# Causal masks of a four-layer attention kernel: step rows in the stacked operands and 32 by 32 corner matmuls

### What does this kernel compute?

```python
# layer 2; layer 4 is alike, with another rotation and other projections
q = _apply_rotary(q, rope)
k = _apply_rotary(k, rope)
scores = jnp.einsum('bhqd,bhkd->bhqk', q, k) * scale
causal_mask = jnp.triu(jnp.ones((Tx, Tx), dtype=bool), 1)
scores = jnp.where(causal_mask, -jnp.inf, scores)
attn = jax.nn.softmax(scores, axis=-1)
out = jnp.einsum('bhqk,bhkd->bhqd', attn, v)
```

### What does the change do?

The mask of a diagonal block is split into blocks of 32. Whether a key lies in a later block of 32 than the query is now told by seven rows of the contraction, partitions 96 to 102: query row r is -1e30 in blocks 0 to r and 0 in the later ones, key row r is 0 in blocks 0 to r and 1 in the later ones, with blocks counted over all 256 tokens. The rows are built once, by VectorE in layer 1, kept in DRAM, and placed by DMA in the three stacks at the start of a layer: query and key rows in layer 2, zeros in the query rows in layer 3, query rows again in layer 4. What is left of the mask, the 32 by 32 triangles on the diagonal, is added after the scores of a tile by corner matmuls, four to a bank, each with 32 columns of the identity as weights and 32 partitions of the bank as output. Per causal batch 32 mask matmuls of 256 columns go, and 96 corner matmuls come in, 64 of them of 64 columns (banks of two heads) and 32 of 128 columns (banks of four heads). ScalarE, which turned all of the bf16 constants from float32 in one instruction, now spreads the corners of the two masks into four copies side by side with eight small ones, and copies the identity with a ninth.

```diff
+ROW_STEP, STEPS, STEP = 96, 7, 32
+STEP_ROWS = slice(ROW_STEP, ROW_STEP + STEPS)
+STEPS_AT = 8
...
+            def step_rows(m, t):
+                if l == 0 and m == STEPS_AT + 1:
+                    sp.wait_ge(steps_built, 4)
+                    for i in range(2):
+                        half = B.steps[i][:, :, :]
+                        for h in (0, H // 2):
+                            sp.dma_start(dram.steps[i][:, h:h + H // 2, :], half).then_inc(steps_saved, DMA)
+                if l == 0 or m >= STACKS:
+                    return
+                need(sp, L.steps_placed, DMA * (2 if l == 1 else 1) * m)
+                if l == 2:
+                    sp.dma_start(B.QS[t][STEP_ROWS, :, :], B.QS[t][ROW_STEP + 8:ROW_STEP + 8 + STEPS, :, :]).then_inc(L.steps_placed, DMA)
+                else:
+                    sp.wait_ge(steps_saved, 4 * DMA)
+                    sp.dma_start(B.QS[t][STEP_ROWS, :, :], dram.steps[0]).then_inc(L.steps_placed, DMA)
+                if l == 1:
+                    sp.dma_start(B.KS[t][STEP_ROWS, :, :], dram.steps[1]).then_inc(L.steps_placed, DMA)
...
+            def corners(tile, width, first, mask):
+                per_bank = BANK // width
+                for bank in range(TILE // BANK):
+                    part = tile[:, bank * BANK:(bank + 1) * BANK].rearrange("p (h k) -> p h k", k=width)
+                    for i in range(P // STEP):
+                        at = slice(i * STEP, (i + 1) * STEP)
+                        t = mm(part[at, :, first + i * STEP:first + (i + 1) * STEP], identb[:, at],
+                               cb(mask)[:, 0:per_bank * STEP].rearrange("p (h k) -> p h k", k=STEP),
+                               start=False, stop=True, loose=True)
+                return t
...
             def stage_m(m, q, s, k):
                 if k == 0:
                     pe.wait_ge(L.stacked[q], SLOTS * DMA * (m + 2 - q))
+                    if l > 0 and m < STACKS:
+                        pe.wait_ge(L.steps_placed, DMA * (2 if l == 1 else 1) * (m + 1))
...
-                    if L.causal and i % per_bank == 0:
-                        diag = tile[:, at:at + BANK].rearrange("p (h k) -> p h k", k=keys)[:, :, keys - P:keys]
-                        for j in range(0, per_bank, 2):
-                            mm(diag[:, j:j + 2, :], identb, cb("maskM").rearrange("p (h k) -> p h k", k=P),
-                               start=j == 0, stop=False, loose=True)
                     t = mm(tile[:, at:at + keys], B.QS[s][0:KM, h0 + i, b * P:(b + 1) * P],
-                           B.KS[s][0:KM, h0 + i, 0:keys], start=not L.causal, stop=True, loose=L.causal)
+                           B.KS[s][0:KM, h0 + i, 0:keys], start=not L.causal or at % BANK == 0, stop=True, loose=L.causal)
+                if L.causal:
+                    t = corners(tile, keys, keys - P, "maskM")
...
             def stage_e(n, p, s, k):
-                    if L.causal and i % per_bank == 0:
-                        diag = tile[:, at:at + BANK].rearrange("p (h k) -> p h k", k=queries)[:, :, 0:P]
-                        for j in range(0, per_bank, 2):
-                            mm(diag[:, j:j + 2, :], identb, cb("maskE").rearrange("p (h k) -> p h k", k=P),
-                               start=j == 0, stop=False, loose=True)
                     t = mm(tile[:, at:at + queries], B.KS[s][0:KE, h, b * P:(b + 1) * P],
-                           B.QS[s][0:KE, h, q0:q0 + queries], start=not L.causal, stop=True, loose=L.causal)
+                           B.QS[s][0:KE, h, q0:q0 + queries], start=not L.causal or at % BANK == 0, stop=True, loose=L.causal)
+                if L.causal:
+                    t = corners(tile, queries, 0, "maskE")
...
 -                    act.activation(constb[:, :], B.staged, ACT.Copy).then_inc(constb_ready, 1)
+                    for name in ("maskM", "maskE"):
+                        a = CONSTB[name][0]
+                        for i in range(P // STEP):
+                            at = slice(i * STEP, (i + 1) * STEP)
+                            corner = B.staged[at, a + i * STEP:a + (i + 1) * STEP].unsqueeze(1).to_broadcast([STEP, 4, STEP])
+                            act.activation(constb[at, a:a + 4 * STEP].rearrange("p (h k) -> p h k", k=STEP), corner, ACT.Copy)
+                    act.activation(constb[:, 0:P], B.staged[:, 0:P], ACT.Copy).then_inc(constb_ready, 1)
...
+            def late(m, p, s):
+                if m == 0:
+                    prepare()
+                if m == STEPS_AT:
+                    for i, (low, high) in enumerate(((MASKED, 0.0), (0.0, 1.0))):
+                        dve.memset(B.steps[i][:, :, :], low).then_inc(steps_built, 1)
+                        dve.wait_ge(steps_built, 2 * i + 1)
+                        for r in range(STEPS):
+                            t = dve.memset(B.steps[i][0:r + 1, :, (r + 1) * STEP:(r + 2) * STEP], high)
+                        t.then_inc(steps_built, 1)
```

More of the change, by code:

```diff
@@ L297, in build @@
         B.wsel = sb("wsel", [P, 2, EXP3])
+        halves = B.rt[:, :, :].rearrange("p a t -> p (a t)").bitcast(BF16).rearrange("p (h t) -> p h t", t=S)
+        B.steps = [halves[32:32 + STEPS, :, :], halves[96:96 + STEPS, :, :]]
         B.mixT, B.x1T = B.sg[:, 0, S:2 * S], B.sg[:, 1, 0:S]
@@ L313, in build @@
         ks_cleared = sem("ks_cleared")
+        steps_built, steps_saved = sem("steps_built"), sem("steps_saved")
         constb_ready = sem("constb_ready")
@@ L349, in build @@
             L.prepared = sem(q + "prepared")
+            L.steps_placed = sem(q + "steps_placed")
             if l > 0:
@@ L390, in build @@
         dram.x, dram.w, dram.ints, dram.out = x_in_dram, weights_dram, ints_dram, out_dram
+        dram.steps = nc.dram_tensor("steps", [2, STEPS, H, S], BF16).ap()
         dram.const, dram.constb = const_dram, constb_dram
-        sync_program(nc, block, B, layer_state, read, dram, const, w_sb, xres, consts_loaded, constb_loaded, w_loaded, cleared, ks_cleared)
+        sync_program(nc, block, B, layer_state, read, dram, const, w_sb, xres, consts_loaded, constb_loaded, w_loaded, cleared, ks_cleared, steps_built, steps_saved)
         tensor_program(nc, block, B, layer_state, ring, ring_at, tile_full, tile_read, pOZ, pY, c, ident, identb, cb, consts_loaded, constb_ready, w_loaded, read)
         scalar_program(nc, block, B, layer_state, full, read, dram, xres, pOZ, w_loaded, constb, constb_loaded, constb_ready, cleared)
-        vector_program(nc, block, B, layer_state, full, read, c, w_loaded, consts_loaded, ks_cleared)
+        vector_program(nc, block, B, layer_state, full, read, c, w_loaded, consts_loaded, ks_cleared, steps_built)
         gpsimd_program(nc, block, B, layer_state, read, c, consts_loaded, cleared, w_loaded)
@@ L403, in slot_rows, with sync_program @@
     return slice(first, first + 4 * HD, 4)
-def sync_program(nc, block, B, layer_state, read, dram, const, w_sb, xres, consts_loaded, constb_loaded, w_loaded, cleared, ks_cleared):
+def sync_program(nc, block, B, layer_state, read, dram, const, w_sb, xres, consts_loaded, constb_loaded, w_loaded, cleared, ks_cleared, steps_built, steps_saved):
     @block.sync
@@ L439, in stack @@
                 passed(sp, L, m - 3, lambda K, i: (K.pv_done, K.TE * (i + 1)))
+                step_rows(m, t)
                 sp.wait_ge(L.hi_ready, m + 1)
@@ L557, in stage_m @@
                     pe.wait_ge(L.stacked[q], SLOTS * DMA * (m + 2 - q))
+                    if l > 0 and m < STACKS:
+                        pe.wait_ge(L.steps_placed, DMA * (2 if l == 1 else 1) * (m + 1))
                 b, h0, heads, keys = m_tiles(L.causal)[k]
                 tile, filled = take(m, "M", k)
-                per_bank = BANK // keys
                 for i in range(heads):
                     at = i * keys
-                    if L.causal and i % per_bank == 0:
-                        diag = tile[:, at:at + BANK].rearrange("p (h k) -> p h k", k=keys)[:, :, keys - P:keys]
-                        for j in range(0, per_bank, 2):
-                            mm(diag[:, j:j + 2, :], identb, cb("maskM").rearrange("p (h k) -> p h k", k=P),
-                               start=j == 0, stop=False, loose=True)
                     t = mm(tile[:, at:at + keys], B.QS[s][0:KM, h0 + i, b * P:(b + 1) * P],
-                           B.KS[s][0:KM, h0 + i, 0:keys], start=not L.causal, stop=True, loose=L.causal)
+                           B.KS[s][0:KM, h0 + i, 0:keys], start=not L.causal or at % BANK == 0, stop=True, loose=L.causal)
+                if L.causal:
+                    t = corners(tile, keys, keys - P, "maskM")
                 t.then_inc(filled, 1)
@@ L587, in stage_e @@
                 tile, filled = take(n, "E", k)
-                per_bank = BANK // queries
                 for i, h in enumerate(heads):
                     at = i * queries
-                    if L.causal and i % per_bank == 0:
```

(15 more changed lines are left out.)

### Where does the old version spend its time?

How to read it: one execution, slowest core, us unless ns; L and a number is a source line. 1 busy time by engine, 2 the same in 40 slices (tenths; PEclk the granted TensorE clock), 3 DMA queues, 4 the chain that set the end, 5 groups by cost and what they waited for, 6 DMA issues and landing times.

```text
span 3692.8 us, 77072 instructions
## 1 busy us (share of the span) xinstructions
PE 3349.8 (91%) x28932; PEld 2417.0 (65%) x28932; DVE 2720.0 (74%) x5482; ACT 1940.5 (53%) x3235; POOL 1376.8 (37%) x1674
## 2 busy tenths in 40 slices
PE   4888888888889999998899999999999999999998
PEld 2555555555567777776677677777777767777776
DVE  7888888888856666665767777777677667777775
ACT  2555555555555555554344444444444446566665
POOL 8999999999721121211111111111111112222221
PEclk7999999999999999999999999999999999999999
DMA  2111111111123322222111111111111112222221
GB/s 90 47 49 49 49 49 49 49 49 49 47 58 92 91 68 66 70 70 57 42 44 51 44 44 44 34 36 46 33 37 45 33 36 69 76 72 73 75 71 48
DMA packets 370130, 203.00 MB, mean 55 GB/s; under 512 B 26976, under 2 KB 367072, under 8 KB 369632
## 3 DMA queue, kind: packets, MB, share of 16 engines
q1 hardware_dynamic: 347232, 181.29, 17.8%
q10 hardware_dynamic: 22528, 16.79, 1.6%
HBM read 28.10 MB, written 16.78 MB: 12 GB/s over the span
## 4 chain that ended last, share of the span: by engine, by line
PE 71%; ACT 11%; DVE 11%; issue 5%; POOL 0%; SPq 0%; ACTq 0%; DMA 0%; DVEq 0%; POOLq 0%
PE ring L524 52%; PE pOZ L524 10%; PE pY L524 6%; ACT prob L862 5%; DVE nm L1118 4%; PE ring L624 2%; ACT wsel L924 2%; ACT g L924 2%; DVE rt L1023 1%; DVE g L1220 1%; DVE tok L1061 1%; ACT sg L913 1%; DVE rt L1019 1%; ACT L862 1%; PE ring L538 1%
## 5 line engine op out<-in xcount | busy, mean ns | idle before, releaser
L1118 DVE TENSOR_REDUCE nm<-ring 128x4 f32<-128x1024 f32 (+1 forms) x896 | 1088.2, 1218 | 318.0 <-PE ring L524 301.3
L862 ACT ACTIVATE prob<-ring 128x1024 f32<-128x1024 f32 x896 | 909.8, 1028 | 570.8 <-PE ring L524 560.6
L524 PE MATMUL ring<-KS,QS 126*128 126x256 bf16 x4096 | 595.8, 260 | 59.1 <-DVE nm L1118 28.3
L524 PE MATMUL ring<-QS,KS 128*128 128x256 bf16 (+1 forms) x4096 | 590.1, 260 | 38.0 <-ACT prob L862 19.5
L524 PE MATMUL ring<-xnT,w_even 128*128 128x256 f32 x2176 | 538.2, 389 | 15.9 <-DVE g L1220 12.9
L524 PE MATMUL pOZ<-prob,V 128*32 128x256 f32 (+1 forms) x8192 | 508.6, 359 | 44.6 <-ACT prob L862 40.9
L524 PE MATMUL ring<-constb_sb 128*128 128x256 bf16 x2048 | 479.0, 274 | 27.1 <-DVE nm L1118 14.2
L524 PEld LDWEIGHTS ring<-KS,QS 126*128 126x128 bf16 x4096 | 361.4, 98 | 202.5 <-issue 54.0
L524 PEld LDWEIGHTS ring<-QS,KS 128*128 128x128 bf16 x4096 | 358.3, 98 | 181.5 <-issue 71.1
L524 PEld LDWEIGHTS ring<-xnT,w_even 128*128 128x128 f32 x2176 | 392.6, 191 | 100.6 <-DVE g L1220 25.1
L1325 POOL TENSOR_SCALAR ve<-mv 128x2 f32<-128x2 f32 x128 | 29.1, 228 | 985.3 <-issue 985.1
(11 more groups left out here) (175 smaller groups left out, 5185.8 us busy)
## 6 DMA issues: line engine op xcount, KB each, us to landing
QS<-parts SPq DMA_DIRECT2D x1152, 64.0 KB
KS<-parts SPq DMA_DIRECT2D x1152, 64.0 KB
xres<-xo SPq DMA_DIRECT2D x96, 128.0 KB, 1.9
x<-xres ACTq DMA_DIRECT2D x96, 128.0 KB, 2.1
x<-x_dram ACTq DMA_DIRECT2D x32, 128.0 KB, 2.1
QS<-nmT SPq DMA_DIRECT2D x256, 8.0 KB, 1.8
out_dram<-xo SPq DMA_DIRECT2D x32, 128.0 KB, 2.0
w_even<-w_dram SPq DMA_DIRECT2D x4, 505.0 KB, 3.6
```

Source lines behind the costliest of these rows:

```text
L524: return pe.matmul(out, lhsT, rhs, start=start, stop=stop, skip_group_check=loose)
L862: act.activation(B.prob[:, k % PROBS, :], tile[:, :], ACT.Exp, scale=SCALE).then_inc(done, 1)
L1118: dve.tensor_reduce(B.nm[:, b, h0:h0 + heads], tile[:, :].rearrange("p (h k) -> p h k", k=keys), AX.X, ALU.max, negate=True).then_inc(done, 1)
```

### What were the times without the change?

| | before |
|---|---|
| time of the profiled execution | 3694.95 us |
| span of the profile | 3692.8 us |
| TensorE matmuls busy | 3349.8 us (91%), 28932 records |
| VectorE busy | 2720.0 us (74%) |
| ScalarE busy | 1940.5 us (53%) |
| GpSimd busy | 1376.8 us (37%) |
| mask matmuls, 128x256 from `constb_sb` | x2048, union of their records 479.0 us, 274 ns each from start to end |
| VectorE's fill of one `KS` stack, 128x2048 f32 | 1.76 us |
| VectorE busy, 150 to 820 us (layer 1) | 590.0 of 670 us |
| granted clock, mean | 0.988 |

### What happened to the run time?

Run time went down by 0.73%.

The changed kernel takes 3668.28 us (median of four executions, 3663.16 to 3670.32) against 3694.57 us for the kernel before in the same comparison: ratio 0.9927, interval 0.9915 to 0.9938. It is faster by 26 us, half of the 54 us that were forecast, and inside the range.

A forecast was written before the change was run, and what follows sets the result against it. TensorE was taken to set the pace in the causal layers. From 3695 us, 64 us saved over 64 batches and 10 us added for the step rows gave 3641 us, with a range from 3575 to 3715 us.

The forecast's parts named there:

- What bounds the causal layers: In the two causal layers TensorE sets the pace, busy 631 of 680 and 523 of 550 us; VectorE and ScalarE have idle time.
- What goes: In each causal batch 32 mask matmuls of 256 columns go, 0.12 or 0.11 us each, about 3.5 us.
- What comes: In each causal batch 96 corner matmuls are added, estimated at 0.022 us each, 2.1 us per batch.
- the lower bound: Per corner matmul about 0.01 us, a quarter of 0.03 to 0.06 us for 64 to 128 columns at the mask's rate.
- the upper bound: Per corner matmul 0.032 us, from the value product in column groups of 32: 32 records in 1.01 us.
- What reaches the end: Of about 1.4 us TensorE saves per causal batch, 1.0 us reaches the end, 64 us in 64 batches.
- the reason given: In causal batches 12 matmuls wait for VectorE's rotation and ScalarE's exponential; with three PSUM tiles faster matmuls meet busy readers earlier.
- The step rows: Building them in layer 1 costs VectorE about 13 us, of which some 10 us reach the end, VectorE being nearly full.
- The way to slower: Narrow matmuls start only every 0.045 us: 96 take 4.3 us against 3.5 us, kernel near 3755 us; chance of slower 0.16.

### Why was the prediction right in direction and twice too large in size?

- **What bounds the causal layers.** The prediction took TensorE to set the pace there. That holds: with TensorE relieved the kernel went from 3694.6 to 3668.3 us, and without any corner matmul to 3605.9 us. How far it holds is the point on what reaches the end.
- **What goes.** The 32 mask matmuls of 256 columns were put at 0.11 to 0.12 us each, about 3.5 us per batch. Tiles of the kernel before and of one without any mask matmul differ by that much: 0.65 to 0.68 us against 0.44 us with two of them. This was right.
- **What comes, the term that was mis-sized.** The 96 corner matmuls were put at 0.022 us each, 2.1 us per batch, between 0.01 and 0.032 us. By themselves they take 0.009 us (64 columns) and 0.015 us (128 columns: 0.12 us for eight), near the lower bound. But the sum had no term for the change between weights of 128 and of 32 columns, twice per tile; with it they cost about 3.0 us per batch, 0.031 us each, hardly below the upper bound. Four score matmuls are done after 0.43 us and the corners start after 0.54 us; the next full-width tile starts 0.10 us later than the corners alone would let it. With the same corners widened to 128 columns of weights the start came after 0.44 us, so neither the accumulation nor the PSUM bank is what is waited for. (Whether it is the width itself or the split into column groups, no run separates.) With both changes eight corners of 64 columns cost 0.28 us, more than the two mask matmuls of 0.23 us that they replace. Only tiles with four mask matmuls gain, and tiles ahead of a value product, whose own weights are 32 columns wide, so that no change back is paid there. TensorE's records cover 0.88 us less in a batch of layer 2 (20.56 to 19.68 us), but 0.28 us of that were two waits for VectorE's maxima; the matmuls themselves save 0.5 to 0.6 us, not 1.4.
- **What reaches the end.** The prediction passed on 1.0 of 1.4 us, 71%. Between the kernel with the step rows alone and the changed one the span fell by 36.4 us (3701.6 to 3665.2) for 54.7 us less under TensorE's records (3351.6 to 3296.9), 67%. Half of the reason given holds: the stretch from the rotation on VectorE to the exponential on ScalarE takes 6.45 us before and after, and what the tiles beside it save only makes TensorE wait longer, 0.59 instead of 0.38 us. The other half, that faster matmuls meet busy readers earlier, went the other way in layer 2: two waits for VectorE's maxima, 0.12 and 0.16 us per batch, fell away. The first of these maxima now begin 5.77 us after the rotation instead of 5.97 us, as two tiles ahead of them, which had held four mask matmuls each, are 0.12 us shorter; in front of the second three tiles now last 2.15 us where they had lasted 2.00 us and a wait. So a batch of layer 2 became 0.66 us shorter on 0.5 to 0.6 us of saved matmul time, and that the share came out near 71% is partly luck. The share falls as more is saved: without any corner the kernel took 3605.9 us, and of the 162 us that left TensorE's records 102 us became idle time.
- **The step rows.** They were put at 10 us. The kernel before with the step rows alone took 3704.0 us, 10.0 us more than 3694.0. The amount was right, the parts were not: VectorE's fills were estimated at 13 us for 4096 and up to 14 times 512 elements per partition, but the code fills eight heads only and sends them to DRAM twice, so they are 2048 and at most 256 elements, 5.6 us in the records. With the waits between them they delay the first rotation of layer 2 by 6.8 us; the rest, some 3 us, lies in small pieces behind it and was not isolated. That the sum came to 10 us is therefore partly luck. Splitting ScalarE's one copy of the constants into nine had no term; it costs another 1.7 us in the changed kernel.
- **The way to slower.** It assumed that narrow matmuls start only every 0.045 us because their loads are not hidden. The loads are indeed exposed, but once per change of width and not once per matmul.

The main cause of the outcome: in a causal batch mask matmuls worth 3.5 us of TensorE gave way to corner matmuls that cost 3.0 us with their changes of width, and the batches became 0.66 us (layer 2) and 0.53 us (layer 4) shorter. Over 64 batches that is some 38 us, of which the nine copies of the constants take 1.7 us: between the kernel with the step rows alone and the changed one 35.7 us are left. Building and placing the step rows costs 10 us of them, which leaves the measured 26 us. The forecast of 54 us missed by the two changes of width per tile, 0.11 and 0.10 us, for which its sum had no term.

The Trainium skill, page "TensorE: Matmul & The Clock Gate", section "Measured speedup vs the span model", puts each further tile of the array that runs beside the first at about 4 ns. The trace agrees for the corners: four of them start within 0.010 us (1303.142 to 1303.152), and eight of 64 columns take 0.07 us. The same page, section "Back-to-back issue gap", gives an issue floor of about 25 ns for matmuls of 1 to 64 columns. The corners with 128 columns of weights came every 0.029 us (0.23 to 0.24 us for eight), which is near it; the narrow ones came every 0.009 us on average, well below it, so for matmuls side by side the measurement decides.

### What carries over to other kernels?

Splitting a matmul into column groups saves streaming time, but price it by the tile and not by the matmul: each change between full-width and narrow weights held TensorE for 0.1 us, so narrow matmuls pay best next to others that are narrow anyway (here the value products), and where they replace more full-width ones (here tiles with four mask matmuls gained, and tiles with two lost). Before shortening TensorE's work, take the part out altogether once: here, with the step rows in place, that run put the most that a cheaper rest of the mask could bring at 98 us (3704.0 less 3605.9), for 217 us under TensorE's records. Count TensorE's work in steps from start to start: overlapping records hide short waits. Moving work so that changes of width fall away gains little where a reader has to free the tile first: with the corners of every second tile put ahead of its scores, next to those of the tile before, the kernel gained 7.4 us, where 53 were expected.

### What did the runs show of the hardware?

- A change of the width of the weights, 128 to 32 columns or back, costs 0.10 to 0.11 us of TensorE at a granted clock of 1.00. Value products behind full-width scores show the same step on the way in, 0.54 us after four score matmuls instead of 0.44 us. The first narrow load starts together with its matmul instead of 0.10 us ahead of it; between loads of 128 columns nothing of this shows.
- Narrow matmuls, four side by side and each with a weight load of its own: eight take 0.07 us with 64 columns and 0.12 us with 128, so the 32-column loads do not set the pace.
- VectorE's fill of 7 partitions by 2048 bf16 elements took 1.76 us for the value -1e30, as long as the fill of 128 partitions by 2048 float32 elements, and 0.91 us for zero, where it ran as 1024 words of 32 bits.
